# Turning the rows of W_in one unit of work later in the last head group of a fused cross-attention, state-space and expert kernel

## The chip, the cores and the metric

The kernel runs on one core of a Trainium2 chip. The metric is the device time of one execution in microseconds (us). The median of three runs of the kernel before is 803.57 us (802.7 to 804.73).

## The reference, cut to what matters

Three residual stages act on x (256 tokens, 512 features): cross-attention onto a context of 4096 rows, a Mamba-style state-space mixer, and a mixture of 8 expert groups.

```python
x = x + xattn(layernorm(x), ctx, ...)   # 16 heads of 32, softmax over 4080 keys, plus a second softmax over the last 16 context rows (dca)
x = x + mixer(layernorm(x), W_in, ...)  # einsum('bld,ed->ble', u, W_in): 2320 rows e of W_in, 512 features d
x = x + ffn(layernorm(x), ...)
```

The mixer's product needs W_in with its features on the partitions, so each block of 128 rows of W_in is transposed, and it is stored as a high part and a low part (the remainder) whose sum is the float32 value.

## The kernel before, in words

Attention (function attend) works through 4 head groups of 4 heads. A head has 16 units u of 256 keys, and t = 16 h + u counts the 64 units of a group. All engines follow an order written out by hand; each engine's queue is in order.

In unit u TensorE (PE) first forms the scores (scores, L1091), two 128 x 256 products into one of two banks ps_e; it must wait until ScalarE (ACT) has read that bank two units earlier with the exponential (L625). It also forms the "max units" of the next head (max_unit, L1062), which VectorE (DVE) reduces (row_max, L727) out of two banks ps_m, so that a max unit waits for the reduction two before it. There are 16 max units in units 0 to 11 of a head, in two places of a unit (halves 0 and 1), and none in the last head of the kernel (h = 3 of the last group). At units 1, 5, 9 and 13 PE does a batch (L1101, L1111): 8 + 8 weighted products and the row sums, which need exponentials that are several units old, and at u = 9 also a fold (L1130). GpSimd (POOL) adds probabilities in pairs for the sums (L526). At u = 13 PE turns the row maxima of the next head (turn_max, L1068) once DVE has them (minus_max, L732 to L736, at u = 11).

In the first three groups, projections for the next group lie between these. The last group has none. There the kernel fills in two other things:

- The transposing of 16 row blocks of W_in, n = 0 to 15, all through the one bank ps_kv. PE does turn_rows(n) (four transposes, L974) in unit t = 4n + 1, before the batch of that unit. It waits for the block's 256 KB to be in one of the two buffers w_row[n % 2] (printed as x), and for the low part of block n - 1. ACT does turned_high(n) (L574) in unit 4n + 2 and, right behind it in its queue, issues the load of block n + 2 (L576). DVE does turned_low(n) (L722) in unit 4n + 3, between its two halves of row maxima. Blocks 0 and 1 are loaded by SP (load_early, L335).
- The small attention onto the last 16 rows (dca_pe, dca_act, dca_dve; lines 597 to 616, 814 to 857 and 997 to 1050), which moves through the bank ps_kt at fixed units. Its scores are made at t = 42, DVE takes their maxima at t = 44 (L851, L852), ACT the exponential at t = 46 (L607), DVE the normalising at t = 47 (L855 to L857), and PE turns the result at t = 48 (L1039).

SyncE (SP) issues in order, in the last group: the copies of the keys for heads 2 and 3 (stack, L316, L321), the last of which wait for the scores of t = 31; four small copies of values (L363); the mixer's parameters (load_mixer_parameters, L1246 to L1254), the last of which are two loads of d_skip, 64 partitions x 8 single floats each; the output weights Wo, 1 MB (L459); then x (L461), which waits for the small attention's scores of t = 42.

Of the kernel before, what the change touches and what calls it, by code (L numbers as in the profile page):

```python
# [39 lines left out]
def two_part(t):  # L40

    return t.bitcast(F32)
# [104 lines left out]
TURNED = 16  # L147


def turned_weights(keep, n):  # L150

    part = slice(n * DM, (n + 1) * DM)
    return [room[:, part].rearrange("p (c m) -> p c m", c=MC) for room in keep.room]
# [8 lines left out]
def attend(nc, io, keep, q_scr, w_scr, b_scr, d_scr):  # L162
# [5 lines left out]
    with ExitStack() as ctx:  # L168
# [58 lines left out]
        xr, qv, qrs, mean = scratch(QT), scratch(QT * H), scratch(QT * H), scratch(KC * H)  # L227
        qn = scratch(2)
        wo, _, xb = after_attention(keep)
        d = Dca(keep.vnew, kc, ksq, kv, krs)  # L230

# [42 lines left out]
        def max_units(u, half, new_group):  # L274

            at = 2 * u + half
            return [m for m in range(MXU) if (m * 7 // 4 if new_group else m * 3 // 2) == at]

        def max_steps(new_group):

            return (13, 14, 15) if new_group else (11, 13, 14)
# [9 lines left out]
        def half_at(t):  # L291

            return HALF_AT.index(t) if t in HALF_AT else None

        def block_at(t, lag):

            done = [HALF_AT[2 * b + 1] + lag for b in range(NB)]
            return done.index(t) if t in done else None

        def turned_at(t, lag):  # L300

            n, odd = divmod(t - lag - 1, 4)
            return n if not odd and 0 <= n < TURNED else None

        def norm_at(t, lag):
            return NORM_AT.index(t - lag) if t - lag in NORM_AT else None

        uses = sorted([(t, 0, k) for k, t in enumerate(HALF_AT)] + [(t + 1, 1, b) for b, t in enumerate(NORM_AT)])
        use_of = {(kind, n): i for i, (_, kind, n) in enumerate(uses)}

        def stack_high(sp, h, c):
# [217 lines left out]
        def _(act):  # L529
# [87 lines left out]
            def group(g, more):  # L617
                for h in range(G):
                    n = g * G + h
                    for u in range(UN):  # L620
                        i = n * UN + u
                        act.wait_ge(s["es_ready"], i + 1)
                        wait(act, "pv_ready", i - PR + 1)
                        wait(act, "pair_ready", (i - PR) // 2 + 1)
                        act.activation(probs(i), ps_e[u % 2][:], ACT.Exp).then_inc(s["p_ready"], 1)  # L625
                        if n and u == 6:
                            out_parts(n - 1, (h - 1) % G)
                        if n and u == 10:
                            head_out(g if h else g - 1, n - 1, (h - 1) % G)
                        t = h * UN + u  # L630
                        if not more and turned_at(t, 1) is not None:
                            turned_high(turned_at(t, 1))
                        if not more:
                            dca_act(t)
                        if more and norm_at(t, 2) is not None:
                            high(g + 1, norm_at(t, 2), False)
                        if more and half_at(t) is not None:
                            values(g + 1, half_at(t), False)
                        if more and block_at(t, 1) is not None:
                            square(g + 1, block_at(t, 1))  # L640
# [38 lines left out]
        def _(dve):  # L679
# [27 lines left out]
            def project(gp, half, red, normed, turned, first):  # L707

                if normed is not None:
                    norm(gp, normed)  # L710
                if half is not None:
                    evacuate(gp, half, first)
                if turned is not None:
                    low(gp, turned, first)
                if red is not None:
                    reduce(gp, red)

            def turned_low(n):

                dve.wait_ge(s["wh_ready"], n + 1)  # L720
                hi, lo = turned_weights(keep, n)
                dve.tensor_tensor(lo, ps_kv[:].rearrange("p (c m) -> p c m", c=MC), two_part(hi), ALU.subtract).then_inc(s["wl_ready"], 1)  # L722

            def row_max(n, u):
                kb, t = divmod(u, QT)
                dve.wait_ge(s["ms_ready"], n * MXU + u + 1)
                dve.reduce_max(mx[:, t, kb:kb + 1], ps_m[u % 2][:, 0:keys_in(kb)], AX.X).then_inc(s["mx_ready"], 1)  # L727

            def minus_max(n):

                dve.wait_ge(s["mx_ready"], n * MXU + MXU)
                dve.tensor_reduce(nm[:], mx[:], AX.X, ALU.max, negate=True).then_inc(s["nm_ready"], 1)  # L732
                dve.wait_ge(s["nm_ready"], n + 1)
                dve.tensor_copy(mp[:, :, 1], nm[:]).then_inc(s["mp_hi"], 1)
                dve.wait_ge(s["mp_hi"], n + 1)
                dve.tensor_tensor(mp[:, :, 2], nm[:], two_part(mp[:, :, 1]), ALU.subtract).then_inc(s["mp_ready"], 1)  # L736

            def max_rows(n, h):

                dve.wait_ge(s["mt_ps"], n + 1)  # L740
                dve.tensor_copy(qg[3 * HD:, h, :], ps_m[0][0:3, 0:LQ]).then_inc(s["qm_ready"], 1)

            def normalise(g):

                dve.wait_ge(s["og_ready"], (g + 1) * G)
                part = LQ // 4
                for i in range(4):
                    cols = slice(i * part, (i + 1) * part)
                    dve.reciprocal(og[:, 1, cols], og[:, 1, cols]).then_inc(s["rden_ready"], 1)
                    yield  # L750
                dve.wait_ge(s["rden_ready"], 4 * g + 4)
                dve.wait_ge(keep.d_out, 16)
                dve.tensor_tensor(keep.ctxT[:, bass.ts(g, LQ)], og[:, 0, :], og[:, 1, :], ALU.mult).then_inc(s["cx_ready"], 1)
                yield

            def group(g, more):
                for h in range(G):
                    n = g * G + h
                    new_group = h == G - 1
                    all_known, _, rows_turned = max_steps(new_group)  # L760
                    for u in range(UN):
                        ahead = more or h + 1 < G
                        if ahead:
                            if u == rows_turned:
                                max_rows(n + 1, (h + 1) % G)
                            for m in max_units(u, 0, new_group):
                                row_max(n + 1, m)
                        t = h * UN + u
                        if more:
                            project(g + 1, half_at(t), block_at(t, 2), norm_at(t, 0), norm_at(t, 3), False)  # L770
                        else:
                            if turned_at(t, 2) is not None:
                                turned_low(turned_at(t, 2))
                            dca_dve(t)
                            output_dve(t)
                        if ahead:
                            for m in max_units(u, 1, new_group):
                                row_max(n + 1, m)
                            if u == all_known:
                                minus_max(n + 1)  # L780
                        if h == 0 and u == 11:
                            steps = normalise(g - 1) if g else iter(())
                        if h == 0 and u >= 11:
                            next(steps, None)
# [74 lines left out]
            def output_dve(t):  # L859

                if t == 57:
                    groups = slice(0, (NG - 1) * LQ)
                    dve.wait_ge(s["cx_ready"], NG - 1)
                    dve.wait_ge(s["d_out_ready"], 2)
                    dve.tensor_tensor(keep.ctxT[:, groups], keep.ctxT[:, groups], d.out[:, groups], ALU.add).then_inc(s["d_c_ready"], 1)
                if t == 59:
                    dve.wait_ge(keep.xb_in, 16)
                    dve.wait_ge(s["d_bo_in"], 16)
                    dve.tensor_tensor(xb, xb, bc(d.bo, 1, QT), ALU.add).then_inc(s["d_xb_ready"], 1)
# [37 lines left out]
            for g in range(1, NG - 1):  # L907
                group(g, True)
            group(NG - 1, False)
            for _ in normalise(NG - 1):  # L910
                pass
            last = slice((NG - 1) * LQ, NG * LQ)
# [1381 lines left out]
```

## Time and profile before

| | us |
|---|---|
| median of 3 runs | 803.57 (802.7 to 804.73) |
| the profiled execution | 803.98 |
| its span, first to last instruction | 802.2 |
| the last head group, from the scores of t = 0 to the last batch | about 410 to 529 |

A timeline row gives the start in us from the span's start, the length in us, the engine, the line, the operation, out <- in, how many instructions it merges, and in brackets the engine's idle time before it with what ended it. Rows of SPq and ACTq are issues of DMAs.

### The profile page before, as it was taken

The numbers are of one execution on the slowest core, as the hardware profiler recorded it, in microseconds if no ns is written. First come the engines' busy times: TensorE is split into PE (matmuls) and PEld (weight loads), VectorE is DVE, ScalarE is ACT, GpSimd is POOL, SyncE is SP. The second block draws the span as 40 slices with busy tenths as digits, with TensorE's granted clock in tenths as the row PEclk, the third lists the DMA queues.
The fourth block names the chain that finished last, engine by engine and source line by source line (L and its number), as shares of the span: only waits on it lengthen the run. The fifth ranks groups of instructions, "written<-read, shape, count | busy, mean of one in ns | idle before, by whom it ended". The sixth has DMA issues, their size and how long they took to land. (4 is left out here: it accounts for less than half of the span.)

```text
span 802.2 us, 13820 instructions
## 1 busy us (share of the span) xinstructions
PE 700.4 (87%) x5281; PEld 530.7 (66%) x5281; DVE 488.0 (61%) x906; ACT 370.6 (46%) x695; POOL 284.0 (35%) x230
## 2 busy tenths in 40 slices
PE   4885799978999889998889885979979789999997
PEld 2783476755677656776554453549945589999986
DVE  4877457764677566766556753125872446776774
ACT  2464246654456555566544443513741334444441
POOL 1464157764577655767543532310000100000000
PEclk9996599998999999999899896899999989999999
DMA  9553632214222134221184333103700403344400
GB/s 245 151 198 94 135 72 54 65 50 105 63 66 65 37 89 101 64 59 41 30 220 123 98 51 119 40 1 134 194 27 1 116 2 109 109 139 154 140 2 27
DMA packets 49086, 71.97 MB, mean 90 GB/s; under 512 B 18414, under 2 KB 30110, under 8 KB 48894
## 3 DMA queue, kind: packets, MB, share of 16 engines
q1 hardware_dynamic: 43710, 64.81, 30.7%
q10 hardware_dynamic: 5312, 6.29, 2.9%
q8 instruction: 42, 0.69, 0.4%
q14 instruction: 22, 0.18, 0.1%
HBM read 40.79 MB, written 5.00 MB: 57 GB/s over the span
## 5 line engine op out<-in xcount | busy, mean ns | idle before, releaser
L526 POOL TENSOR_TENSOR probs_room<-probs_room 128x512 f32<-128x512 f32 x128 | 165.4, 1310 | 207.9 <-PE ps_o L1111 188.5
L625 ACT ACTIVATE probs_room<-ps_e 128x512 f32<-128x512 f32 x256 | 148.3, 600 | 172.6 <-PE ps_e L1091 170.5
L727 DVE TENSOR_REDUCE row_max<-ps_m 128x1 f32<-128x512 f32 (+1 forms) x256 | 168.5, 683 | 83.2 <-PE ps_m L1062 81.8
L1062 PE MATMUL ps_m<-k_stack,q_group 96*128 96x512 f32 (+1 forms) x256 | 118.2, 477 | 19.5 <-DVE row_max L727 8.5
L1091 PE MATMUL ps_e<-q_group,k_stack 99*128 99x256 f32 x512 | 113.9, 310 | 9.0 <-ACT probs_room L625 7.3
L1091 PEld LDWEIGHTS ps_e<-q_group,k_stack 99*128 99x128 f32 x512 | 92.1, 200 | 42.4 <-issue 20.8
L497 POOL TENSOR_TENSOR k_rstd<-k_var,minus_half 128x16 f32<-128x16 f32 x32 | 95.2, 2975 | 2.5
L1062 PEld LDWEIGHTS ps_m<-k_stack,q_group 96*128 96x128 f32 x256 | 50.5, 203 | 55.7 <-issue 23.1
L1111 PE MATMUL ps_o<-probs_room,ones_hd 128*32 128x256 f32 x512 | 55.2, 414 | 1.1 <-POOL probs_room L526 1.1
L1101 PE MATMUL ps_o<-probs_room,v 128*32 128x256 f32 x512 | 44.6, 438 | 0.0
L1101 PE MATMUL ps_o<-probs_room,v_new 128*32 128x256 f32 x512 | 41.9, 423 | 0.0
L951 PE MATMUL ps_kt<-w_group,ctx_T_hi 128*128 128x256 f32 x216 | 39.5, 284 | 0.0
L688 DVE TENSOR_TENSOR k_centred<-ps_kt,b_group 128x256 f32<-128x256 f32 x27 | 11.5, 424 | 37.8 <-PE ps_kt L951 37.8
L951 PEld LDWEIGHTS ps_kt<-w_group,ctx_T_hi 128*128 128x128 f32 x216 | 32.4, 192 | 0.6
L1111 PEld LDWEIGHTS ps_o<-probs_room,ones_hd 128*32 128x32 f32 x512 | 19.8, 120 | 17.6 <-issue 7.5
L951 PE MATMUL ps_kv<-w_group,ctx_T_hi 128*128 128x256 f32 x168 | 30.5, 283 | 0.0
L705 DVE TENSOR_TENSOR k_T_lo<-x,k_T_hi 128x512 fp32r<-128x512 f32 x32 | 22.7, 710 | 9.6 <-ACT k_T_hi L555 9.3
L722 DVE TENSOR_TENSOR ctx_T_lo<-ps_kv,ctx_T_hi 128x512 fp32r<-128x512 f32 x16 | 11.0, 686 | 27.3 <-ACT ctx_T_hi L574 27.1
L1346 POOL TENSOR_TENSOR y_rstd<-y_rstd,minus_half 128x2 f32<-128x2 f32 x1 | 0.7, 695 | 75.8 <-DVE y_rstd L1568 75.8
L951 PEld LDWEIGHTS ps_kv<-w_group,ctx_T_hi 128*128 128x128 f32 x168 | 26.2, 190 | 1.0
L1101 PEld LDWEIGHTS ps_o<-probs_room,v 128*32 128x32 f32 x512 | 16.7, 120 | 14.8 <-issue 7.7
L2013 DVE TENSOR_TENSOR down_T_lo<-ps_wt,down_T_hi 128x512 fp32r<-128x512 f32 (+1 forms) x24 | 16.5, 687 | 14.5 <-ACT down_T_hi L2006 14.5
(354 smaller groups left out, 1421.9 us busy)
## 6 DMA issues: line engine op xcount, KB each, us to landing
k_stack<-k_T_hi SPq DMA_DIRECT2D x128, 128.0 KB, 2.4
k_stack<-k_T_lo SPq DMA_DIRECT2D x64, 128.0 KB, 2.5
down_rows<-L_ffn_down_proj_w SPq DMA_DIRECT2D x8, 704.0 KB
v<-ctx SPq DMA_DIRECT2D x8, 512.0 KB, 5.5
gate_rows<-L_ffn_gate_proj_w SPq DMA_DIRECT2D x8, 512.0 KB, 3.9
up_rows<-L_ffn_up_proj_w SPq DMA_DIRECT2D x8, 512.0 KB, 5.5
x<-L_attn_W_in ACTq DMA_DIRECT2D x14, 256.0 KB, 2.9
w_scratch<-k_stack SPq DMA_DIRECT2D x1, 2048.0 KB, 9.0
```

Source lines behind the costliest of these rows:

```text
L497: pool.tensor_tensor(krs[:, b % KS, :], kv[:, b, :], mhalf[:], ALU.pow).then_inc(s["kpow_ready"], 1)
L526: pool.tensor_tensor(prs[:, pair % 2, :], probs(n * UN + 2 * j), probs(n * UN + 2 * j + 1), ALU.add).then_inc(s["pair_ready"], 1)
L625: act.activation(probs(i), ps_e[u % 2][:], ACT.Exp).then_inc(s["p_ready"], 1)
L688: dve.tensor_tensor(kc[:, hv // 2 % KR, half, :].rearrange("p (t h) d -> p t h d", t=2), src[:, :, :, 0:HD], bias, ALU.add).then_inc(s["kv ...
L705: dve.tensor_tensor(ktl[:, ks], ktf, two_part(kth[:, ks]), ALU.subtract).then_inc(s["ktlo_ready"], 1)
L727: dve.reduce_max(mx[:, t, kb:kb + 1], ps_m[u % 2][:, 0:keys_in(kb)], AX.X).then_inc(s["mx_ready"], 1)
L951: last = pe.matmul(bank[:, t * 2 * P:(t + 1) * 2 * P], a[:, c, tok], weights[:, w, c, :], start=i == 0, stop=i == len(passes) - 1)
L1062: pe.matmul(ps_m[u % 2][:, 0:m], qg[0:3 * HD, h, t * P:(t + 1) * P], kst[h % 2][0:3 * HD, kb * BK:kb * BK + m], start=True, stop=True).the ...
L1091: last = pe.matmul(ps_e[u % 2][:, t * LQ:(t + 1) * LQ], kst[h % 2][:, ks:ks + P], qg[:, h, :], start=True, stop=True)
L1101: last = pe.matmul(ps_o[h % 2][row:row + HD, 0:LQ], values_of[g % 2][:, 2 * u + t, h * HD:(h + 1) * HD], pr[:, (n * UN + u) % PR, t, :], s ...
L1111: last = pe.matmul(ps_o[h % 2][row:row + HD, LQ:], ones[:], prs[:, pair % 2, t * LQ:(t + 1) * LQ], start=False, stop=j >= UN // 2 - 2, ski ...
L2013: dve.tensor_tensor(lo, keep.ps_t[(j * NT + n) % 2][0:r, 0:w], two_part(hi), ALU.subtract).then_inc(keep.wt_lo, 1)
```

## The change

The unit in which block n is turned becomes 4n + 2 on PE, 4n + 3 for the high part (and the load of block n + 2) on ACT, and 4n + 4 for the low part on DVE. The low part of block 15 would fall in unit 64, which doesn't exist, so DVE does it behind the group. The turn at u = 2, 6, 10, 14 stands in the unit behind the batch's; in PE's unit the order stays scores, first-half max units, turn_rows, dca_pe, turn_max, batch, second-half max units.

```diff
         def turned_at(t, lag):
 
-            n, odd = divmod(t - lag - 1, 4)
+            n, odd = divmod(t - lag - 2, 4)
             return n if not odd and 0 <= n < TURNED else None
...
             for g in range(1, NG - 1):
                 group(g, True)
             group(NG - 1, False)
+            turned_low(TURNED - 1)
             for _ in normalise(NG - 1):
                 pass
```

## Rows read from the trace of the kernel before

**Rows 1.** First line of the page: the span.

```profile
span 802.2 us, 13820 instructions
```

**Rows 2.** Stretches of the last head group: length, busy us (count), granted clock, DMA, GB/s.

```profile
412.00:465.50 53.50, 47.93 (x335) 27.16 (x334) 35.29 (x67) 22.02 (x42) 21.32 (x18) 0.87 0.47 126
465.50:486.60 21.10, 18.89 (x149) 12.31 (x148) 12.29 (x20) 11.45 (x21) 9.88 (x8) 1.00 0.34 67
...
492.80:506.00 13.20, 10.79 (x71) 6.20 (x71) 2.75 (x5) 3.65 (x7) 2.50 (x2) 0.52 0.08 21
```

**Rows 3.** What PE, and then DVE, waited for from 405 to 535: us, times, longest.

```profile
PE ps_kv L974 <- DMA x<-L_attn_W_in: 6.2, 1, 6.2
PE ps_m L1062 <- DVE row_max L727: 3.7, 12, 0.5
...
DVE probs_room L749 <- ACT probs_room L569: 7.2, 1, 7.2
```

**Rows 4.** The moved operations of ACT and DVE, by tile: ns min/median/max.

```profile
L574 ACT ACTIVATE ctx_T_hi<-ps_kv x16: 574/592/605, 415.0 to 525.1; 128x512 fp32r<-128x512 f32 x16
L722 DVE TENSOR_TENSOR ctx_T_lo<-ps_kv,ctx_T_hi x16: 669/690/693, 416.2 to 525.8; 128x512 fp32r<-128x512 f32 x16
```

**Rows 5.** Timeline, t = 34 to 41: from the end of one batch over two cycles.

```profile
469.59 0.50 PE L1062 MATMUL ps_m<-k_stack,q_group 96*128 96x512 f32 x1
...
472.08 0.68 DVE L722 TENSOR_TENSOR ctx_T_lo<-ps_kv,ctx_T_hi 128x512 fp32r<-128x512 f32 x1
...
472.68 1.96 DVE L727 TENSOR_REDUCE row_max<-ps_m 128x1 f32<-128x512 f32 x3
...
473.42 0.50 PE L1062 MATMUL ps_m<-k_stack,q_group 96*128 96x512 f32 x1 [0.46 <-DVE row_max L727]
...
473.75 0.60 PE L974 MATMUL ps_kv<-ident,x 128*128 128x128 f32 x4
...
475.71 0.51 PE L1091 MATMUL ps_e<-q_group,k_stack 99*128 99x256 f32 x2
...
477.86 0.69 DVE L722 TENSOR_TENSOR ctx_T_lo<-ps_kv,ctx_T_hi 128x512 fp32r<-128x512 f32 x1
...
482.41 0.50 PE L1062 MATMUL ps_m<-k_stack,q_group 96*128 96x512 f32 x1
```

**Rows 6.** Timeline, turns and cycle ends at the lower granted clock.

```profile
440.80 0.50 PE L1062 MATMUL ps_m<-k_stack,q_group 96*128 96x512 f32 x1
...
445.66 1.05 PE L974 MATMUL ps_kv<-ident,x 128*128 128x128 f32 x4
...
449.37 0.80 PE L1091 MATMUL ps_e<-q_group,k_stack 99*128 99x256 f32 x2
...
461.43 1.08 PE L974 MATMUL ps_kv<-ident,x 128*128 128x128 f32 x4 [0.95 <-DVE ctx_T_lo L722]
```

**Rows 7.** Timeline of the issues: SP's from t = 31, and ACT's of block 11.

```profile
465.87 1.14 SPq L316 DMA_DIRECT2D k_stack<-k_T_hi  x2
...
473.92 1.37 SPq L1254 DMA_DIRECT2D d_skip<-L_attn_D  x2
...
475.39 0.56 SPq L459 DMA_DIRECT2D v_new<-L_xattn_Wo  x1
...
476.38 0.33 ACTq L576 DMA_DIRECT2D x<-L_attn_W_in  x1
```

**Rows 8.** All DMA packets from 476 to 484: count, MB, share of 16 engines.

```profile
q1 hardware_dynamic: 809, 0.00, 4.5%
```

**Rows 9.** L576 issued at 476.4 (block 11): time to landing.

```profile
DMA to landing us min/median/max: 16.4/16.4/16.4
```

**Rows 10.** Timeline behind the stall, t = 45 to 50.

```profile
492.78 1.11 PE L974 MATMUL ps_kv<-ident,x 128*128 128x128 f32 x4 [6.19 <-DMA x<-L_attn_W_in]
...
501.37 1.06 PE L1039 MATMUL ps_kt<-ident,k_centred 128*64 128x128 f32 x4 [2.06 <-DVE k_centred L857]
...
505.96 0.51 PE L1091 MATMUL ps_e<-q_group,k_stack 99*128 99x256 f32 x2
```

## Prediction

> **What bounds the kernel now.** I read the page, then the last head group alone, the only place the diff touches: busy time and granted clock by stretch, PE's waits, the timeline unit by unit, and the issues of DMAs. The profiled execution took 803.98 us with a span of 802.2 us [rows 1]; I add up against that execution. The median of the runs is 0.41 us less. About 0.3% (2.4 us) is what a measurement of this kernel can tell from no change.
>
> In the last group PE is the engine that everything returns to: 47.9 us busy of 53.5 in the first stretch [rows 2]. But it is not bound by its work alone. A cycle of four units has two phases. In the batch PE works alone for 1.4 us (2.3 with the fold), and ACT and DVE run dry. In the other phase PE issues short scores and max units and is paced by the other two: 12 waits for row maxima, 3.7 us [rows 3]. Something put in the paced phase on PE is partly free, and something put on DVE or ACT under the batch is free; the reverse is dear. The reader is to see this in [rows 5]: the low part at 472.08 stands ahead of the row maxima at 472.68; the next max unit starts at 473.42 after a wait of 0.46 for them; then the transposes at 473.75, and only then the batch.
>
> One stall stands out. From 486.6 to 492.8 PE does nothing: turn_rows(11), at t = 45, waits 6.2 us for its block [rows 3]. The block's load was issued at 476.38 and took 16.4 us [rows 7, 9]. Between 476 and 484 no queue but SP's moved a packet: 809 tiny ones, 4.5% of 16 engines, less than one engine's time (1/16 is 6.3%) [rows 8]. They are d_skip's, issued at 473.92 just before Wo (475.39) [rows 7]. So the two d_skip loads close the way to everything issued behind them, from either queue. Behind the stall the clock is 0.52, the lower of the two levels (1.2 GHz), until 506 [rows 2], and at 501.37 PE waits again, 2.06 us, for the small attention's normalising [rows 10], whose exponential sat on ACT behind the high part of block 11.
>
> The Trainium skill ("DMA: Bandwidth & Descriptors", section "Queues, rings and completion order") says that each DMA engine takes turns between the queue rows that have work for it. By that rule ACT's load would not wait behind SP's; the 16.4 us of this trace disagree, and I go by the trace.
>
> **The change, part by part.** Nothing is added or removed: 64 transposes, 16 high parts (592 ns), 16 low parts (690 ns) and 14 loads move [rows 4]. Durations of a turn: 0.5 us of PE's queue at the full clock, 1.0 at the lower (0.60 and 1.05 us for four with the pipelined end) [rows 5, 6].
>
> Cycle t = 34 to 37, from 469.59, hand-walked with the same durations. Before, the fifth row maximum starts at 472.68 + 0.41 = 3.1 to 3.8 after the cycle's start, because the low part has 0.68 of DVE; the last max unit follows at 3.83, the turn at 4.16, the batch at 4.7, the next scores at 6.12 [rows 5]. After, the turn goes behind the first scores (0.8 to 1.4). It pushes the third row maximum by about 0.25. The fifth ends at 3.45, the last max unit starts at 3.5, and the batch at 3.9. The low part runs after it on DVE, 3.45 to 4.15, two more maxima to 5.5, all under the batch, which ends at 5.3. Saved: 0.8.
>
> The cycle 38 to 41 (6.70 us, 475.71 to 482.41 [rows 5]) has the low part at 477.86 ahead of the maximum that the last max unit needs, and the high part between two exponentials for which the scores wait. The same walk puts the batch at 3.2 in place of 4.4: saved 1.2.
>
> The other cycles by the same two patterns:
> - t = 1: the turn leaves, 0.5.
> - t = 2 to 5: 0.8. t = 6 to 9: 1.5, as its turn runs at the lower clock.
> - t = 10 to 13: the turn at u = 10 joins an unbroken PE phase, 0.35 stays.
> - t = 14 to 17: the turn hides in the wait for an exponential, 0.5.
> - t = 18 to 21: at the lower clock, 1.3 (turn 1.05 at 445.66 [rows 6]). t = 22 to 25: 1.15.
> - t = 26 to 29: the turn waits 0.95 for its bank and holds up the batch, and the low part stands before the row maxima's negation [rows 6]: 1.2.
>
> Sum to t = 29: 7.3 us. In t = 30 the turn of block 7 now lies ahead of the scores of t = 31, on which SP's chain hangs: 0.5 of it is lost for SP. Everything from d_skip to the landing of block 11 follows SP: it comes 7.3 - 0.5 = 6.8 us sooner, not more, whatever is saved in t = 32 to 46 (the stall takes it up).
>
> Where PE meets the late block: at t = 46 instead of t = 45, that is behind the batch, turn_max and the scores of t = 46. The stall itself shortens only by about a microsecond, to about 5, but what has to be done behind it shrinks. Before: 492.78 to 505.96, 13.2 us, for turn, turn_max, batch, four scores, the wait of 2.06, a turn and a batch [rows 10]. After: turn 1.0, scores 47 and 48 1.6, L1039 0.9, scores 49 with their wait 0.7, batch 2.3: 6.5 us at the same low clock. The wait of 2.06 is gone, since ACT's exponential (t = 46) no longer stands behind block 11's high part and DVE's normalising runs within the stall. Saved: 6.7. The next cycle probably still runs at the lower clock, where it ran at the full one: +1.0 (0 to 2.4, below).
>
> Rest: t = 50 to 53, the turn ahead of L1039 delays a chain over ACT, +0.3; 54 to 57, paced by ACT, 0; 58 to 61, -0.55; t = 62, where the turn joins unbroken PE work, +0.54. Together +0.3. The last low part lies in the 7.2 us for which DVE waits before the last normalise [rows 3]; if that cover were gone it would cost 0.69. The loads move a unit, and no other than block 11's is needed soon after.
>
> **Sum:** -6.8 - 6.7 + 1.0 + 0.3 = -12.2. 803.98 - 12.2 = 791.8 for the profiled execution, 791.4 for the median.
>
> Bounds. The front savings could be 0 if the walk misses releases, or 9.5 if the lower clock spells vanish too (clock 0.87 in that stretch [rows 2]).
>
> **Rivals.**
>
> *The order at the DMA queues flips.* Wo goes out 9.5 us behind the end of the scores of t = 31 (475.39 - 465.87 [rows 7]). By my walk block 11's load goes out 9.8 behind it in the new order (10.5 before). If it gets ahead of Wo, the block lands soon after the gate opens at about 484.5 on the old scale, near PE's arrival at t = 46 (487.2), and there is no stall. Then PE reaches t = 50 at about 493 on the old scale instead of 505.96, bounded by the normalising chain. That saves 13 + 7.3, with +0.3: 20 us, 784. Against it: 0.3 us is missing. The skill's rule above, were it at work here, would also leave no stall.
>
> *Only the move of the stall pays.* The front savings are 0, as batches are late for other reasons, and SP's chain comes 0.5 later: -6.7 + 1.0 + 0.3 + 0.5 = -4.9, 799. For it: waits named for row maxima are only 3.7 us [rows 3].
>
> *Block 10 is caught too.* Its load moves from t = 34 to 35, closer to d_skip at 473.92. Then the stall is at t = 42 and behind it lie four more units, a batch and the normalising chain, 5 us more than before; with the front savings, 802. Against it: it goes out some 4 us before d_skip.
>
> *Slower: the lower clock spreads.* A cycle of the same make takes 8.6 us with the clock low in most of it (440.80 to 449.37 [rows 6]) and 6.1 at the full clock [rows 5], 2.4 more. Five more cycles of the 16 at the lower level eat the gain; seven give 808. For it: the clock falls after thin PE stretches, and turns now stand elsewhere. Against it: they move into the thin stretches.
>
> **Numbers.** Forecast 0.42; flip 0.26; only the stall 0.16; block 10 0.07; slower 0.09. The likeliest is 791.4, its own range 788 to 795. The range 782 to 800 takes in the flip and the stall-only case and leaves out 2 in 10. Faster by over 0.3%: 0.84; within: 0.07; slower: 0.09.
>
> **What would show it.** L974's wait for W_in at t = 46, of about 5 us, behind a batch; no wait of L1039 for L857; cycle 34 to 37 of 5.3 us; L722 inside batches; L576 of block 11 just behind Wo. It is wrong if the cycles up to t = 29 don't shorten by 7 us in all, if block 11 leaves ahead of Wo, or if the granted clock up to 486 is far from 0.87 to 1.00.

## The result and the profile after

| | before | after |
|---|---|---|
| median, us (lowest to highest, runs) | 803.13 (800.18 to 804.73, 4) | 781.01 (779.68 to 784.23, 4) |
| the profiled execution | 803.98 | 779.68 |
| its span | 802.2 | 778.0 |
| last head group, scores of t = 0 to scores of t = 63 | 115.9 | 94.4 |

The ratio is 0.9732, with a 95% interval of 0.9691 to 0.9773. Of the 24.2 us between the spans, 21.4 lie in the last head group; of the rest, 2.5 lie behind it, where nothing was changed. Lines behind L908 have moved down by one. The page's first line, which answers to [rows 1]:

```profile
span 778.0 us, 13820 instructions
```

Stretches of the group: the front up to the scores of t = 31, the next 20 us, PE's stall, what was done behind it, and the end (columns as in [rows 2]):

```profile
412.00:456.50 44.50, 41.70 (x337) 25.34 (x328) 36.48 (x66) 22.51 (x43) 23.38 (x19) 0.96 0.61 151
456.50:476.80 20.30, 19.50 (x174) 12.78 (x172) 14.39 (x25) 11.23 (x21) 8.23 (x7) 1.00 0.35 62
476.80:479.00 2.20, 0.43 (x2) 0.22 (x2) 1.06 (x3) 1.11 (x2) 2.05 (x2) 1.00 0.95 366
479.00:484.30 5.30, 5.17 (x39) 3.10 (x40) 1.83 (x4) 2.65 (x5) 0.44 (x1) 0.68 0.69 244
```

Next to [rows 2] nearly the same PE work (x337, x335) of the front is done in 44.5 us where it took 53.5, at a clock of 0.96 in place of 0.87, and the low-clock stretch of 13.2 us is one of 5.3. What PE waited for from 405 to 515:

```profile
PE ps_kv L975 <- DMA x<-L_attn_W_in: 1.8, 1, 1.8
...
PE ps_m L1063 <- DVE row_max L727: 0.8, 2, 0.5
```

The stall of 6.2 us is 1.8, and 12 waits for row maxima have become 2 [rows 3]. The timeline of t = 34 to 41, which answers to [rows 5]:

```profile
459.12 0.50 PE L1063 MATMUL ps_m<-k_stack,q_group 96*128 96x512 f32 x1
...
459.66 2.68 DVE L727 TENSOR_REDUCE row_max<-ps_m 128x1 f32<-128x512 f32 x4 [0.63 <-PE ps_m L1063]
...
459.94 0.60 PE L975 MATMUL ps_kv<-ident,x 128*128 128x128 f32 x4
...
462.26 0.68 DVE L722 TENSOR_TENSOR ctx_T_lo<-ps_kv,ctx_T_hi 128x512 fp32r<-128x512 f32 x1
...
462.40 0.50 PE L1063 MATMUL ps_m<-k_stack,q_group 96*128 96x512 f32 x1
...
464.26 0.50 PE L1092 MATMUL ps_e<-q_group,k_stack 99*128 99x256 f32 x2
...
467.60 0.68 DVE L722 TENSOR_TENSOR ctx_T_lo<-ps_kv,ctx_T_hi 128x512 fp32r<-128x512 f32 x1
...
469.84 0.50 PE L1063 MATMUL ps_m<-k_stack,q_group 96*128 96x512 f32 x1
```

Four row maxima now run unbroken, the last max unit (462.40) waits for none, and the low part starts at 462.26, just ahead of the batch, whose first product stands at 462.83. Cycle 34 to 37 takes 5.14 us (6.12 before), cycle 38 to 41 5.58 (6.70 before).

The issues that answer to [rows 7]:

```profile
456.60 1.14 SPq L316 DMA_DIRECT2D k_stack<-k_T_hi  x2
...
464.62 1.38 SPq L1255 DMA_DIRECT2D d_skip<-L_attn_D  x2
465.95 0.33 ACTq L576 DMA_DIRECT2D x<-L_attn_W_in  x1
466.11 0.56 SPq L459 DMA_DIRECT2D v_new<-L_xattn_Wo  x1
```

Block 11's load left 0.16 us ahead of Wo: 9.35 us behind L316, Wo 9.51. The forecast had 9.8 against 9.5. All DMA packets from 470 to 474, then those from 474 to 475 (queue, count, MB, share of 16 engines), and the landing of block 11:

```profile
q1 hardware_dynamic: 367, 0.00, 4.1%
```

```profile
q1 hardware_dynamic: 90, 0.00, 4.1%
q10 hardware_dynamic: 3, 0.01, 1.6%
```

```profile
DMA to landing us min/median/max: 13.0/13.0/13.0
```

q10 is ACT's queue. It moved nothing until 10 us behind the issue of d_skip (464.62), and then block 11 needed some 4 us more. Behind the stall, as in [rows 10]:

```profile
479.03 0.66 PE L975 MATMUL ps_kv<-ident,x 128*128 128x128 f32 x4 [1.80 <-DMA x<-L_attn_W_in]
...
480.27 0.90 PE L1040 MATMUL ps_kt<-ident,k_centred 128*64 128x128 f32 x4
...
484.10 0.51 PE L1092 MATMUL ps_e<-q_group,k_stack 99*128 99x256 f32 x2
```

From the late block to the scores of t = 50 it is 5.1 us where it was 13.2, and L1040 follows without the 2.06 us for the normalising. That wait is covered by the stall rather than gone, as a4 below shows.

### The profile page after: what moved, and what is told of

It reads as the page before. It is cut to its first block and busy times, and to the rows that moved or that the text cites. A ratio compares the mean times of both kernels' runs of the same rounds, so it can differ in the third digit from the quotient of the medians.

```text
span 778.0 us, 13820 instructions
## 1 busy us (share of the span) xinstructions
PE 687.5 (88%) x5281; PEld 524.3 (67%) x5281; DVE 489.8 (63%) x906; ACT 370.3 (48%) x695; POOL 285.6 (37%) x230
## 5 line engine op out<-in xcount | busy, mean ns | idle before, releaser
L526 POOL TENSOR_TENSOR probs_room<-probs_room 128x512 f32<-128x512 f32 x128 | 167.1, 1322 | 184.4 <-PE ps_o L1112 161.9
L1063 PE MATMUL ps_m<-k_stack,q_group 96*128 96x512 f32 (+1 forms) x256 | 117.4, 472 | 17.1 <-DMA k_stack<-k_T_lo 7.6
L1102 PE MATMUL ps_o<-probs_room,v_new 128*32 128x256 f32 x512 | 43.9, 438 | 0.0
L1102 PE MATMUL ps_o<-probs_room,v 128*32 128x256 f32 x512 | 38.9, 394 | 0.0
L1112 PEld LDWEIGHTS ps_o<-probs_room,ones_hd 128*32 128x32 f32 x512 | 19.3, 117 | 17.5 <-issue 6.5
L2007 ACT ACTIVATE gate_T_hi<-ps_wt 128x352 fp32r<-128x352 f32 x32 | 14.7, 464 | 24.9 <-PE ps_wt L1986 24.8
L1102 PEld LDWEIGHTS ps_o<-probs_room,v_new 128*32 128x32 f32 x512 | 16.4, 120 | 14.6 <-issue 6.8
L2014 DVE TENSOR_TENSOR down_T_lo<-ps_wt,down_T_hi 128x512 fp32r<-128x512 f32 (+1 forms) x24 | 16.5, 687 | 14.4 <-ACT down_T_hi L2007 14.4
```

Source lines behind the costliest of these rows:

```text
L526: pool.tensor_tensor(prs[:, pair % 2, :], probs(n * UN + 2 * j), probs(n * UN + 2 * j + 1), ALU.add).then_inc(s["pair_ready"], 1)
L1063: pe.matmul(ps_m[u % 2][:, 0:m], qg[0:3 * HD, h, t * P:(t + 1) * P], kst[h % 2][0:3 * HD, kb * BK:kb * BK + m], start=True, stop=True).the ...
L1102: last = pe.matmul(ps_o[h % 2][row:row + HD, 0:LQ], values_of[g % 2][:, 2 * u + t, h * HD:(h + 1) * HD], pr[:, (n * UN + u) % PR, t, :], s ...
L1112: last = pe.matmul(ps_o[h % 2][row:row + HD, LQ:], ones[:], prs[:, pair % 2, t * LQ:(t + 1) * LQ], start=False, stop=j >= UN // 2 - 2, ski ...
L2014: dve.tensor_tensor(lo, keep.ps_t[(j * NT + n) % 2][0:r, 0:w], two_part(hi), ALU.subtract).then_inc(keep.wt_lo, 1)
```

## The experiments

"Units 1, 2, 3" stands for the units (mod 4) of the transposes, the high part and the low part. "Late d_skip" means that SP issues the two d_skip loads at the end of attention. "Group" is the time from the scores of t = 0 to those of t = 63 in the profiled execution, with its mean granted clock. Ratios are against executions of the kernel before made beside each (medians 802.72 to 805.63); the rows a1 to a4, b1 to b3, c1 to c3 and d1 with d2 share one such set each, and across sets the ratios are to be compared, not the medians. The last two columns come from one execution of each kernel.

| kernel | units | d_skip | median us | ratio (95%) | group us | clock |
|---|---|---|---|---|---|---|
| before | 1, 2, 3 | in place | 803.13 | | 115.9 | 0.87 |
| after | 2, 3, 4 | in place | 781.01 | 0.9732 (0.9691, 0.9773) | 94.4 | 0.96 |
| a1_turn1_dskip_late | 1, 2, 3 | late | 796.53 | 0.9930 (0.9901, 0.9959) | 108.5 | 0.92 |
| a2_dve_later | 1, 2, 4 | late | 802.82 | 0.9997 (0.9967, 1.0028) | 112.0 | 0.92 |
| a3_dve_act_later | 1, 3, 4 | late | 798.00 | 0.9971 (0.9936, 1.0006) | 119.0 | 0.87 |
| a4_all_later | 2, 3, 4 | late | 779.01 | 0.9721 (0.9667, 0.9775) | 91.4 | 1.00 |
| b1_block11_behind_wo | 2, 3, 4 | in place | 782.51 | 0.9706 (0.9659, 0.9753) | 94.8 | 0.98 |
| b2_wo_behind_block11 | 1, 2, 3 | in place | 799.05 | 0.9930 (0.9902, 0.9958) | 108.9 | 0.92 |
| b3_turn_at_3 | 3, 4, 5 | late | 775.28 | 0.9635 (0.9595, 0.9675) | 92.4 | 0.96 |
| c1_transposes_alone | 2, 2, 3 | late | 784.57 | 0.9799 (0.9754, 0.9844) | 101.7 | 0.93 |
| c2_low_kept_at_3 | 2, 3, 3 | late | 798.06 | 0.9956 (0.9922, 0.9990) | 108.4 | 0.92 |
| c3_filler | 1, 2, 3 | late | 812.06 | 1.0126 (1.0066, 1.0187) | 123.8 | 0.94 |
| d1_old_place_1_of_4 | 1, 2, 3 | late | 789.08 | 0.9828 (0.9765, 0.9891) | 104.6 | 0.90 |
| d2_new_place_1_of_4 | 2, 3, 4 | late | 782.15 | 0.9747 (0.9688, 0.9805) | 94.9 | 0.93 |

**The stall apart from the placing.** a1 is the kernel before with the two d_skip loads taken out of load_mixer_parameters and issued late:

```diff
             sp.dma_start(d.bo, io["L0_xattn_bo"].partition_broadcast(P)).then_inc(s["d_bo_in"], 16)
+            sp.wait_ge(s["es_ready"], NG * G * UN)
+            load_d_skip(sp, io, keep)
```

> The kernel before, with only the two d_skip loads issued at the end of attention instead of just ahead of Wo. If the two loads close the DMA path for what is issued behind them: block 11 lands some 4 us after its issue, the stall of 6.2 us at t = 45 goes, and with it the stretch at the lower clock behind it (13.2 us that would be about 9): about 792 us. If Wo's own megabyte is what delays block 11: the stall stays and the time stays at 803. Either way the front cycles (t = 1 to 41) stay as long as before.

Block 11, issued at 474.51 and 2.1 us behind Wo, landed 4.3 us later instead of 16.4:

```profile
DMA to landing us min/median/max: 4.3/4.3/4.3
```

So d_skip is what holds the block back. But the kernel gained 7.6 us, not 12: cycles at the lower clock turned up elsewhere (38 to 41 took 8.65 us against 7.04 before, scores to scores). a4 adds the change to a1:

```diff
-            n, odd = divmod(t - lag - 1, 4)
+            n, odd = divmod(t - lag - 2, 4)
...
+            turned_low(TURNED - 1)
```

> The kernel after with the d_skip loads late: transposes, high and low parts one unit later (units 2, 3, 4). No block's load can be caught. If the reordering is worth what the front cycles of the changed kernel show (10.6 us to t = 30, about 12 in all) it lies 12 to 14 us below a1, about 778 to 780, and 7 to 9 us below a3, the transposes' share. If the race of block 11's load with Wo made the most of the change, it lies only 5 to 8 us below a1.

17.5 us faster than a1 by the medians, with the low clock gone from the group in the profiled execution. The rows of stretches, a1 and then a4, show PE's same instructions in less time (694 between the two scores in both; the counts differ by where the windows cut):

```profile
411.20:519.70 108.50, 95.00 (x693) 55.90 (x694) 57.98 (x103) 50.30 (x95) 44.93 (x37) 0.92 0.38 102
```

```profile
410.30:501.70 91.40, 83.94 (x695) 52.44 (x695) 58.44 (x102) 49.90 (x94) 46.46 (x37) 1.00 0.46 121
```

Of the ten cycles from t = 2 to 42, nine ran wholly at the full clock in at least one profile of either place (before, a1, b2 and after, a4, b1). The shortest of each sum to 56.3 us in the old place and 48.5 in the new: 7.9. The tenth, 26 to 29, never did so in the old place; its shortest there, 8.05 with 2.4 us at the low level, is 1.2 above the new one. So the placing is worth 7.9 to 9.1 of the 17.1 us between the two groups, and most of the other 8 to 9 goes with a1's 17 us at the low level.

That split holds for this pair of executions. a4's is the fastest of its five (773.87 against a median of 779.01) and has the highest clock over the whole kernel, 0.959 where the others have 0.949 to 0.957; the two profiled executions differ by 23.5 us, the medians by 17.5. So the share of the clock is known roughly.

a4 has no stall, and the wait for the normalising is back:

```profile
PE ps_kt L1042 <- DVE k_centred L859: 1.8, 1, 1.8
```

**Moving one engine alone.** a2 is a1 with DVE's low part alone one unit later:

```diff
-                            if turned_at(t, 2) is not None:
-                                turned_low(turned_at(t, 2))
+                            if turned_at(t, 3) is not None:
+                                turned_low(turned_at(t, 3))
```

> a1 with DVE's low part alone one unit later (units 1, 2, 4). If half of the front gain is the low part leaving the place ahead of the row maxima: each of some 9 cycles with such a place shortens by up to 0.6 us, 4 to 5 us below a1. If the gain of the change is mainly the transposes' place on PE: under 1.5 us below a1.

> a1 with the high part (and the load) and the low part one unit later, the transposes where they were (units 1, 3, 4). The high part leaves the place between two exponentials for which scores wait: 1 to 2 us below a2. If ACT's place is of no account: as a2.

a3 moves ACT's high part as well. Both failed my expectation: they are no better than a1, a2 6.3 us worse and a3 1.5, which is within the noise. PE's waits in a2:

```profile
PE ps_kv L977 <- DVE ctx_T_lo L724: 7.2, 11, 1.5
```

The one bank ps_kv chains the three steps. If only the last moves, the next transposes wait for it, and that wait stands right ahead of the batch. The waits for row maxima did fall, from 4.4 us in a1 to 2.0, so the gain was there and was paid back at the bank.

> a1 with the transposes alone one unit later: units 2, 2, 3. The high part then follows the transposes in the same unit and DVE's low part keeps its place ahead of the row maxima. If the gain lies mostly in the transposes leaving the place right before the batch (0.5 us of PE's queue at the full clock, 16 times, partly hidden): 4 to 6 us below a1, about 791. If it lies in the combination, which lets the low part run under the batch: at most 3 us below a1, since the late transposes make the high and low parts late for the exponentials and maxima behind them.

> a4 with DVE's low part in its old unit: units 2, 3, 3. The row maxima of that unit then wait for the high part of the same unit. If the low part's leaving of the place ahead of the maxima is worth 0.6 us in each of some 9 cycles: 5 to 9 us above a4, with the waits of the max units for row maxima back at about 4 us. If not: as a4.

c1 and c2 are a4 with other lags (0, 0, 1 and 0, 1, 1 in place of 0, 1, 2). c1 moves the transposes alone and has most of the gain: its ratio is 0.0131 below a1's, 10.5 us (12.0 by the medians), where a4's is 0.0209 below. At the full clock its two cycles 34 to 37 and 38 to 41 take 5.40 and 6.60 us from scores to scores, against 5.79 and 7.04 before (a1's second ran partly at the low level) and 4.80 and 5.91 in a4: the transposes' place is worth 0.4, the place of the high and low parts 0.6 to 0.7. Sixteen times 0.4 is some 6 us, so part of c1's gain is something else; over all its executions the clock of the whole kernel is 0.948 to 0.959, as in a4, where a1 has 0.936 to 0.947. The wait that c1 keeps is the old one:

```profile
467.73 0.50 PE L1064 MATMUL ps_m<-k_stack,q_group 96*128 96x512 f32 x1 [0.45 <-DVE row_max L729]
```

c2 differs from c1 only in the unit of the high part, and is 13.5 us slower: its low part waits for the high part in the middle of the row maxima, and PE for both:

```profile
PE ps_m L1064 <- DVE row_max L729: 6.2, 7, 1.3
```

**The cost of the transposes themselves.**

```diff
-                for c in range(MC):
+                for c in range(MC if n == 0 else 1):
```

> a1 (units 1, 2, 3) with one transpose in place of four for blocks 1 to 15; three quarters of each of these W_in blocks are left out, so the mixer's input projection is not the reference's. It prices the transposes in their old place: if they are fully exposed before the batch, 15 x 0.38 us (three quarters of 0.5) = 5.7 us below a1 at the full clock, in cycles of about 5.4 and 6.7 in place of 5.8 and 7.05; if partly hidden, less.

> a4 (units 2, 3, 4) with the same three quarters of each block left out. If the new place is nearly free: at most 0.15 us per cycle, 2 us below a4. If the transposes are as dear there as in the old place: 5 to 6 us below a4. And if thin PE work in the paced phase alone brings the lower clock: its time in the group rises from 3.4 us towards 20 and the run may even be slower than a4; if the clock stays, it doesn't hang on this quarter of PE's work.

At the full clock, three transposes fewer shorten most cycles in the old place by 0.33 us (34 to 37: 5.46 against 5.79 in a1; 22 to 25: 6.71 against 7.04 in b2; 10 to 13 by nothing). In the new place they shorten those up to t = 41 by 0 to 0.1 (2 to 5: 4.79, a4 4.80; 6 to 9: 5.93 in both), and 42 to 45 and 54 to 57 by 0.3. So four cost some 0.44 in the old place, as c1 has it, and next to none in the new up to t = 41. Yet d2 is no faster than a4 (the intervals overlap); its group ran 13.7 us at the low level, a4's none.

**The order at the queues.** b1 is after, with block 11's load issued by ACT in t = 40:

```diff
-                if n + 2 < TURNED:
+                if n + 2 < TURNED and n != 9:
...
+                        if not more and t == 40:
+                            load_next(9)
```

> The kernel after, with only block 11's load issued in t = 40 instead of t = 39 on ACT, which puts it about 0.6 us behind Wo's issue instead of 0.16 ahead. If the order against Wo decides when it lands: it lands some 17 us after its issue, the stall at t = 46 grows from 1.8 to about 5 us, the lower clock follows it, and the time is about 6 to 8 us above the kernel after, 787 to 789. If the block lands when the d_skip loads are through, whatever stands ahead of it: within 1 us of the kernel after.

b2 is the kernel before, with Wo held until block 9's high part is done, so that block 11 goes first:

```diff
+            sp.wait_ge(s["wh_ready"], 10)
             sp.dma_start(wo,
```

> The kernel before, with only Wo's issue held back until block 9's high part is done, so that block 11's load stands ahead of it. If the order decides: block 11 lands about 14 us after the first d_skip issue, near 488 in place of 492.8, the stall at t = 45 shrinks from 6.2 to 1 to 2 us and little of the lower clock follows: 795 to 797. If not: 803.

PE at the late block, in b1 and then in b2:

```profile
481.72 0.66 PE L981 MATMUL ps_kv<-ident,x 128*128 128x128 f32 x4 [3.92 <-DMA x<-L_attn_W_in]
```

```profile
486.00 0.66 PE L975 MATMUL ps_kv<-ident,x 128*128 128x128 f32 x4 [1.89 <-DMA x<-L_attn_W_in]
```

Behind Wo the stall is 3.9 us, ahead of it 1.8 (after) and 1.9 (b2). From the first d_skip issue to the landing of block 11 it was 18.9 us before and 16.4 in b1, both behind Wo, and 14.4 in after and 14.5 in b2, both ahead of it. b1's median is within the noise of after's (1.5 us above it by the medians, where I had expected 6 to 8 if the order decides). b2 came out 5.6 us below the kernel before by the ratio; its groups differ by 7.0 in the profiles, of which 4.3 lie in the stall.

**The clock, and one place further.** c3 is a1 with four idle transposes of a constant tile in unit 4n + 4, behind the low part:

```diff
+                        if not more and turned_at(t, 3) is not None and turned_at(t, 3) < TURNED - 1:
+                            pe.wait_ge(s["wl_ready"], turned_at(t, 3) + 1)
+                            keep_busy(pe, keep, ps_kv, 4)
```

> a1 with four idle transposes on PE in each unit 4n + 4 (15 times, 60 in all), into the bank between two blocks. They add about 0.25 us of PE's queue each at the full clock, partly in PE's waits for row maxima. If thin PE stretches are what brings the lower clock, and the lower clock is a large part of what the change gains: the low-clock time of the group falls from 20 us to 10 or less and the run is 1 to 4 us faster than a1. If the clock does not depend on it, or costs little: 2 to 5 us slower than a1.

It tells nothing of the clock: its own waits, below, come to 10.8 us.

```profile
PE ps_kv L90 <- DVE ctx_T_lo L724: 10.8, 13, 2.9
```

> a4 with everything one more unit later (transposes in units 3, 7, 11, 15, high part one and low part two units behind). The transposes stay off the batch's unit, but now DVE's low part falls in the batch's own unit and ACT's high part two exponentials behind. If what counts is only that nothing stands right before the batch: as a4. If the place before the last max unit counts: the transposes at u = 3 stand just ahead of the scores and max unit that the batch waits for, and the time is 2 to 5 us above a4.

b3 has the lowest median here. It and a4 were timed in different sets, their intervals touch, and b3's profiled group is no shorter, so that it beats a4 is not shown. But it isn't the 2 to 5 us above a4 of the second branch of my expectation: nothing is lost by one place further.

## Why the prediction was off

The forecast was 791.4 (782 to 800), faster at 0.84. It is faster, but by 22 us instead of 12, and 781.0 lies just outside the range. The group, cut at the events on which the forecast's sum rests (us against before):

| part | forecast | b1 (forecast's own order) | after |
|---|---|---|---|
| t = 0 to SP's chain (L316) | -6.8 | -10.6 | -9.0 |
| L316 to PE's start on block 11 | 0 | -2.3 | -4.5 |
| from there to t = 50 | -6.7 | -8.4 | -8.1 |
| t = 50 to 63 | +1.3 | +0.2 | +0.2 |
| sum | -12.2 | -21.0 | -21.4 |

**The walk held.** It gave 7.3 us up to t = 29 (6.8 up to SP's chain) and 0.8 + 1.2 for the two cycles walked, 9.3 in all; at the full clock t = 0 to 42 is 8.3 to 9.5 shorter. Part of that agreement is luck, since some of my terms were turns at the lower clock, which are dearer. The two cycles came as 0.98 and 1.12. The low parts lie at the batches, the last max unit waits no more, and the transposes are nearly free where they now stand (d1, d2). One working doesn't add up: 472.68 is where the fourth row maximum of the cycle starts, 3.1 us into it, and not the fifth with 0.41 added. The saving doesn't hang on it.

**The step that failed is the clock's term,** 4.7 of the 9.2 us by which the group of the kernel after beats the forecast. I took each cycle's saving at the clock which it had before ("the turn runs at the lower clock", "at the same low clock"), and added 1.0 for a low cycle more. The new order has fewer low cycles: 0.96 in place of 0.87 over the group. The front of b1 held no low clock, where before had 13.6 us of it, and b1 goes 3.8 us beyond the forecast there; after held 3.4 us of it and goes 2.2 beyond. Behind the stall the low level lasted 3.4 us instead of 17, which makes up most of the other 1.7 + 1.1. I had named the vanishing of the low spells as a bound (9.5) and priced its opposite as a rival; I gave the good side no chance of its own.

**The landing of block 11 was fixed to SP's chain, a term of 0; it measured -4.5,** the rest of the 9.2. In b1, behind Wo as forecast, it is -2.3: the block lands 2.5 us sooner after d_skip's issue than before, and why is open. The other 2.2 come with the order.

**The flip happened, and was overpriced.** The margin of 0.3 us was measured as -0.16. The rival gave 784 for the flip and 791.4 without it; after and b1 measure 781.0 and 782.5. The stalls differ by 2.1 us, the medians by 1.5, within their noise, so up to some 3 us for the order is not excluded. A shorter stall also uncovers the wait for the normalising (1.8 us in a4). The rival took the whole 6.2 us of stall and the low clock behind it as the prize of the order, but in b1, without the flip, 3.4 us of low clock were left there.

**Of the other rivals**, "only the move of the stall pays" and "block 10 is caught" fell: a4 gains 17.5 us over a1, where neither has the stall, so the placing pays without it, and the only wait for W_in in after is that at t = 46. "The lower clock spreads" had the right lever and the wrong sign. Two of the signs by which the forecast was to be called wrong did not catch the miss: the cycles up to t = 29 shortened by more than 7 us, and the clock up to the stall lay between 0.87 and 1.00. The third, block 11 ahead of Wo, did.

**The page's rule.** The Trainium skill ("DMA: Bandwidth & Descriptors", section "Queues, rings and completion order") has each engine take turns between the queue rows. ACT's queue moved nothing from 470 to 474 though block 11's load had been waiting on it since 465.95, and in a1 the same load took 4.3 us. My use of the rule, that ACT's load would not wait, disagrees with these rows too. Whether the rule itself fails is not shown: it is for rows that have work for an engine, and the trace doesn't tell whether ACT's load had come that far. Which load goes first once the way is open follows the order of issue (16.4 and 18.9 us from d_skip behind Wo, 14.4 and 14.5 ahead of it).

**Open.** Why the low clock went is not isolated. In the group it was 0 to 7 us in the profiles with units 2, 3, 4 or 3, 4, 5 and all four transposes, and 14 to 31 in those with other units, and d2, with less work on PE in the thin phase, had 13.7. The clock over the whole kernel says the same of every execution, more weakly: 0.949 to 0.959 with those units, 0.926 to 0.952 before. This fits a clock that falls when PE is thin, and a turn placed there keeping it up. But c1 and c2 have the turn in the same place and 13.7 and 17.1 us of low clock in the group, so the place alone doesn't do it, and the experiment meant to show it (c3) failed. The span less the group was between 680.8 us (a4) and 690.6 us (c3) over these profiles, so single profiles say nothing of the 2.8 us outside the group.

## What to carry to other kernels

Where engines with orders written out by hand alternate between a phase that paces them all and one in which only one works, put every side job of an engine into the phase in which that engine idles, and move the steps that share a buffer in their order: here the last of the three alone lost 6.3 us (a2), because the next first step then waited for it, the first alone gained 10 to 12 (c1), and all three 17.5 (a4). Price such a move at the clock that the new order will have, and give the disappearance of low-clock cycles a chance as well as their spread. Loads of single floats, a thousand of them here, belong where no other load is needed for the next 16 us.

## What the runs showed of the hardware that was not expected

- Two loads of 2 KB (64 partitions of 8 single floats each) kept the loads issued behind them on both issuing queues from moving for about 10 us: the first packet of block 11 or Wo starts 10.2 to 10.7 us after the first d_skip issue in before, after, b1 and b2. The 256 KB behind them landed 12.1 to 16.4 us after its issue; with them gone, after 4.3 (a1) and 5.4 (a4).
- A low-clock spell costs a cycle of this kernel 1.6 us (6 to 9: 8.66 in before, 7.06 in a1; 38 to 41: 8.65 in a1, 7.04 in before; scores to scores). The spells fell on other cycles in each kernel. d2, with three quarters of the transposes gone, gained nothing over a4 (ratios 0.9747 and 0.9721, with overlapping intervals).
